# Landmark attention on three lanes beside the other blocks on a fourth, in a four-block transformer kernel

**Trace summary.** One profiled execution on the slowest core, in us unless ns is written; L12 is line 12 of the kernel. 1 busy time (PEld: TensorE's weight loads), 2 busy tenths in 40 slices (PEclk: granted clock), 3 DMA queues, 4 the chain that ended last, 5 costly groups with the idle time before them and its releaser, 6 DMA issues.

```text
span 3506.0 us, 58694 instructions
## 1 busy us (share of the span) xinstructions
PE 2876.1 (82%) x21827; PEld 2249.4 (64%) x21827; DVE 2199.3 (63%) x7008; ACT 1789.0 (51%) x4471; POOL 1317.6 (38%) x1400
## 2 busy tenths in 40 slices
PE   4779999999999999956878957788768778587886
PEld 2358888888888888844656545575446565365654
DVE  4346666666666666646656775567766567755676
ACT  4644544544454445434555645655546556356564
POOL 2434433433343343428261044721182520547110
PEclk9579999999999999977988868998879898798997
DMA  1000000000000000020000000000000000000000
GB/s 28 1 1 1 2 1 1 1 2 1 1 1 2 1 1 1 1 69 1 1 1 1 1 13 1 1 1 1 7 7 1 1 1 1 12 1 1 1 1 7
DMA packets 18909, 15.83 MB, mean 5 GB/s; under 512 B 2880, under 2 KB 17344, under 8 KB 18624
## 3 DMA queue, kind: packets, MB, share of 16 engines
q1 hardware_dynamic: 18624, 12.07, 1.2%
HBM read 9.97 MB, written 2.10 MB: 3 GB/s over the span
## 4 chain that ended last, share of the span: by engine, by line
PE 23%; POOL 11%; DVE 10%; ACT 9%; DMA 1%; issue 1%; SPq 0%; POOLq 0%; DVEq 0%
ACT work L910 4%; PE psum L1162 3%; POOL work L996 3%; PE psum L857 3%; POOL work L1000 3%; DVE work L784 3%; ACT work L1196 2%; PE psum L1154 2%; PE psum L1170 2%; POOL work L989 2%; POOL work L990 2%; PE psum L859 1%; PE psum L812 1%; PE psum L1043 1%; PE psum L848 1%
## 5 line engine op out<-in xcount | busy, mean ns | idle before, releaser
L626 POOL TENSOR_TENSOR a_turn<-a_turn,a_raw 128x544 f32<-128x544 f32 (+1 forms) x384 | 441.8, 1161 | 806.1 <-DVE a_raw L559 806.0
L410 PE MATMUL psum<-a_state 128*128 128x136 f32 x3072 | 414.3, 287 | 0.5 <-DVE a_state L565 0.5
L415 PE MATMUL psum<-a_raw 128*128 128x136 f32 x3072 | 406.1, 283 | 5.8 <-DVE a_raw L559 5.8
L410 PEld LDWEIGHTS psum<-a_state 128*128 128x128 f32 x3072 | 381.9, 194 | 29.8 <-issue 28.8
L415 PEld LDWEIGHTS psum<-a_raw 128*128 128x128 f32 x3072 | 374.3, 191 | 39.4 <-issue 28.2
L498 ACT ACTIVATE a_turn<-a_state 128x544 f32<-128x544 f32 (+1 forms) x320 | 182.0, 580 | 353.2 <-DVE a_state L565 351.7
L559 DVE SCALAR_TENSOR_TENSOR a_raw<-a_state,psum 128x544 f32<-128x544 f32 x384 | 275.1, 719 | 113.9 <-PE psum L410 109.8
L728 POOL TENSOR_TENSOR small<-small,minus_half 128x2 f32<-128x2 f32 x144 | 99.7, 694 | 641.7 <-DVE small L722 640.8
L565 DVE SCALAR_TENSOR_TENSOR a_state<-psum,a_turn 128x544 f32<-128x544 f32 x320 | 229.9, 722 | 115.9 <-PE psum L415 68.2
L1196 ACT ACTIVATE work<-work,small 128x128 f32<-128x128 f32 (+1 forms) x512 | 190.7, 445 | 174.4 <-DVE small L1227 174.4
L910 ACT ACTIVATE work<-work,small 128x128 f32<-128x128 f32 (+1 forms) x512 | 218.2, 510 | 106.2 <-DVE small L958 106.2
(11 more groups left out here) (244 smaller groups left out, 6712.3 us busy)
## 6 DMA issues: line engine op xcount, KB each, us to landing
stream<-in_x SPq DMA_DIRECT2D x4, 512.0 KB, 6.2
x<-in_x SPq DMA_DIRECT2D x16, 128.0 KB, 2.2
out<-x SPq DMA_DIRECT2D x16, 128.0 KB, 1.8
b_wqkv<-in_b_wqkv SPq DMA_DIRECT2D x2, 768.0 KB, 5.4
f_w<-in_f_w SPq DMA_DIRECT2D x2, 341.0 KB, 6.1
b_rope<-in_b_rope SPq DMA_DIRECT2D x2, 256.0 KB, 4.3
b_wo<-in_b_wo SPq DMA_DIRECT2D x2, 256.0 KB, 5.9
d_w<-in_d_w SPq DMA_DIRECT2D x2, 256.0 KB, 2.8
```

What stands on the lines that cost most here:

```text
L410: mm = pe.matmul(out_of(j), st[:, j, 0:P], st[:, j, :], start=True, stop=True)
L415: mm = pe.matmul(out_of(j), diff[:, j, 0:P], diff[:, j, :], start=True, stop=True)
L626: pool.tensor_tensor(lin[:, :, columns], part[:, :, columns], diff[:, :, columns], ALU.subtract).then_inc(*did("pool.lin"))
```

**Timings so far.**

| | before |
|---|---|
| median of 3 runs | 3525.76 us (3521.71 to 3526.41) |
| profiled execution | 3507.38 us, span 3506.0 us |
| TensorE busy | 2876.1 us (82%), 21827 matmuls |
| VectorE busy | 2199.3 us (63%) |
| ScalarE busy | 1789.0 us (51%) |
| GpSimd busy | 1317.6 us (38%) |
| mean granted TensorE clock | 0.891 |
| data moved by DMA | 15.83 MB |

**Reference program.**

```python
# block 1: landmark (Nystrom) attention, 16 heads of 8, 128 landmarks
kernel_1 = softmax(Q @ K_lm.T); kernel_2 = softmax(Q_lm @ K_lm.T); kernel_3 = softmax(Q_lm @ K.T)
V = kernel_2.T / max(sum(kernel_2, axis=-2))       # one maximum for the whole batch
for _ in range(6):
    KV = kernel_2 @ V
    V = 0.25 * V @ (13 * I - KV @ (15 * I - KV @ (7 * I - KV)))
X = (kernel_1 @ V) @ (kernel_3 @ values)
# block 2: two layers of windowed attention (8 heads of 64, rotary, window 64) and a gated feed-forward
# block 3: causal attention with linear bias, 16 heads of 8
# block 4: eight experts of rank 64, the best two by gate
x = x + layernorm(block(layernorm(x)))             # for each of the four
```

**Patch.** Kernel 2 goes to DRAM as it is computed, eight heads in one transfer, and comes back four heads at a time in two buffers, two groups ahead. The landmark stage's buffers are views of the other blocks' buffers, the weights of all blocks are loaded at the start, and the barrier between the stages is gone. Lanes 0, 1 and 2 take the 16 landmark sequences (6, 5 and 5); lane 3 takes the other blocks of sequences 0 to 6, each as soon as its landmark attention has been emitted; lanes 0 to 2, when they have no landmark sequence left, take the other blocks of the remaining nine, three each. A lane whose sequence isn't ready emits nothing in that round.

```diff
+A_LANES = (0, 1, 2)
-def interleave(programs, stagger):
-    left = [[programs[n], n * stagger] for n in range(len(programs))]
+def interleave(programs, starts):
+    left = [list(entry) for entry in zip(programs, starts)]
...
+        a_of = {lane: list(range(n, n_seq, len(A_LANES))) for n, lane in enumerate(A_LANES)}
+        early = min(n_seq, 7)
+        b_of = {lane: list(range(early + n, n_seq, len(A_LANES))) for n, lane in enumerate(A_LANES)}
+        b_of[3] = list(range(early))
...
+        kern2_dram = nc.dram_tensor("kern2", [n_seq, P, HEADS_A, P], F32, kind="Internal").ap()
-            kern2 = sb(a, "kern2", [P, n_seq * HEADS_A, P])
...
+        whole = [w[:, :, :].rearrange("p n c -> p (n c)") for w in work]
+        raw = [w[:, 0:8 * P].rearrange("p (r m) -> p r m", r=8) for w in whole]
+        turn = [w[:, 8 * P:8 * P + 8 * MW] for w in whole]
+        state = [w[:, 8 * P + 8 * MW:8 * P + 12 * MW].rearrange("p (j c) -> p j c", j=4) for w in whole]
...
+        kern_buf = [[t[:, 2 * n:2 * n + 2, :].rearrange("p c t -> p (c t)").rearrange("p (j m) -> p j m", j=4) for n in range(2)]
+                    for t in k_turn]
...
+        def pool_kern2(lane):
...
+                    if stored[lane].count:
+                        pool.wait_ge(*stored[lane].all())
+                    for h in range(2):
+                        pool.wait_ge(*at(f"dve.inv{h}"))
+                        pool.tensor_tensor(kern_buf[lane][h], exps[h], bc(small[lane][:, 16 * h + 12:16 * h + 16], P),
+                                           ALU.mult).then_inc(*did(f"pool.kern{h}"))
+                    sp.wait_ge(*at("pool.kern1"))
+                    sp.dma_start(kern2_dram[b, :, 4 * g:4 * g + 8, :], k_turn[lane][:, :, :].rearrange("p c t -> p (c t)").rearrange(
+                        "p (j m) -> p j m", j=8)).then_inc(*stored[lane].one())
...
+        def load_kern2(lane, b, g):
+            a, first = g % 2, 2 * (g // 2)
+            heads = kern2_dram[b, :, 8 * a:8 * a + 8, :].rearrange("p (k j) m -> p k j m", k=2)
+            sp.dma_start(kern_buf[lane][g % 2].rearrange("p (k j) m -> p k j m", k=2),
+                         heads[:, :, first:first + 2, :]).then_inc(*kern_in[lane][g % 2].one())
...
+                    pe.wait_ge(*kern_in[lane][g % 2].all())
+                    for j in range(4):
+                        mm = pe.transpose(b1[:, j * P:(j + 1) * P], kern(j), ident[:, :])
...
+                    after = (b, g + 2) if g < QUADS - 2 else (a_of[lane][n + 1], g + 2 - QUADS) if b != a_of[lane][-1] else None
+                    if after:
+                        sp.wait_ge(*at("pe.row"))
+                        load_kern2(lane, *after)
...
+                    if g == QUADS - 1:
+                        a_done[b] = at("dve.written")
...
-            interleave([(pe_nystrom(n), dve_nystrom(n), act_nystrom(n), pool_nystrom(n)) for n in range(min(LANES, n_seq))], 6)
-
-        nc.all_engine_barrier()
...
         def pe_sequences(lane):
             did, at = seq.of(lane)
-            for b in range(lane, n_seq, LANES):
+            for b in b_of[lane]:
+                while b not in a_done:
+                    yield
...
         def dve_sequences(lane):
             did, at = seq.of(lane)
-            for b in range(lane, n_seq, LANES):
+            for n, b in enumerate(b_of[lane]):
+                while b not in a_done:
+                    yield
+                dve.wait_ge(*a_done[b])
...
-        interleave([(pe_sequences(n), dve_sequences(n), act_sequences(n), pool_sequences(n)) for n in range(min(LANES, n_seq))], 3)
+        def pe_lane(lane):
+            if lane in a_of:
+                yield from pe_nystrom(lane)
+            yield from pe_sequences(lane)
...
+        interleave([(pe_lane(n), dve_lane(n), act_lane(n), pool_lane(n)) for n in range(LANES)], (0, 8, 16, 0))
```

More of the change, by code:

```diff
@@ new lines, in bass_four_blocks @@
+        feat = [t[:, 4 * P:4 * P + SEQ] for t in turn]
+        q_t, k_all = [t[:, 0, :] for t in q_turn], [t[:, 1, :] for t in q_turn]
+        q_lm, k_lm = [t[:, 2, 0:P] for t in q_turn], [t[:, 2, P:SEQ] for t in q_turn]
+        kern_buf = [[t[:, 2 * n:2 * n + 2, :].rearrange("p c t -> p (c t)").rearrange("p (j m) -> p j m", j=4) for n in range(2)]
+                    for t in k_turn]
+        v_ext = c_values
+        w_ext = [sb(top, f"a_w{n}", [P, 4, HD_A + 1]) for n in range(LANES)]
+        few = [t[:, 7, 0:4 * HD_A].rearrange("p (j d) -> p j d", j=4) for t in raw]
@@ new lines, in bass_four_blocks @@
+        stats, moments, deviation, rstd = (raw[n].rearrange("p r m -> p (r m)")[:, 0:n_tiles * w].rearrange(
+            "p (t s) -> p t s", s=w) for n, w in enumerate((6, 2, 1, 1)))
+        root_scale = 1.0 / math.sqrt(math.sqrt(HD_A))
+        ident_load, a_load = Loads(nc, top, "load_ident"), Loads(nc, top, "load_a")
+        sp.dma_start(ident[:, :], io["ident"]).then_inc(*ident_load.one())
+        x_load = []
+        for g in range(0, n_tiles, TG):
+            x_load.append(Loads(nc, top, f"load_x{g}"))
+            sp.dma_start(stream[:, g:g + TG, :], x_dram[:, g:g + TG, :]).then_inc(*x_load[-1].one())
@@ L672, in bass_four_blocks @@
+        for dst, src in ((wq[:, :], "a_wq"), (wk[:, :], "a_wk"), (wv[:, :], "a_wv"), (bq[:, :], "a_bq"),
+                         (bk[:, :], "a_bk"), (bv[:, :], "a_bv"), (pick[:, :], "pick")):
+            sp.dma_start(dst, io[src]).then_inc(*a_load.one())
         x_in = [Loads(nc, top, f"load_x_lane{n}") for n in range(LANES)]
@@ L675, in bass_four_blocks @@
         cd_load = Loads(nc, top, "load_cd")
-        for n in range(min(LANES, n_seq)):
-            sp.dma_start(x_buf[n][:, :, :], x_dram[:, TPS * n:TPS * n + TPS, :]).then_inc(*x_in[n].one())
+        for lane, b in ((lane, b_of[lane][0]) for lane in range(LANES) if b_of[lane]):
+            sp.dma_start(x_buf[lane][:, :, :], x_dram[:, TPS * b:TPS * b + TPS, :]).then_inc(*x_in[lane].one())
         sp.dma_start(band[:, :], io["b_band"]).then_inc(*b_load[0].one())
@@ new lines, in bass_four_blocks @@
+        dve.memset(eps[:, :], LN_EPS).then_inc(*norm_step())
+        for k, g in enumerate(range(0, n_tiles, TG)):
+            tiles, group = range(g, g + TG), slice(g, g + TG)
+            dve.wait_ge(*x_load[k].all())
+            for t in tiles:
+                mark = dve.bn_stats(stats[:, t, :], stream[:, t, :])
+            mark.then_inc(*norm_step())
+            dve.wait_ge(norm_dve, n_norm[0])
+            for t in tiles:
+                mark = dve.bn_aggr(moments[:, t, :], stats[:, t, :])
+            mark.then_inc(*norm_step())
+            act.wait_ge(norm_dve, n_norm[0])
+            act.activation(deviation[:, group, 0], moments[:, group, 1], ACT.Sqrt, bias=eps[:, 0:1]).then_inc(norm_act, 1)
+            dve.wait_ge(norm_act, k + 1)
+            dve.reciprocal(rstd[:, group, 0], deviation[:, group, 0]).then_inc(*norm_step())
+            dve.wait_ge(norm_dve, n_norm[0])
+            for t in tiles:
+                mark = dve.tensor_scalar(stream[:, t, :], stream[:, t, :], moments[:, t, 0:1], rstd[:, t, :],
+                                         ALU.subtract, ALU.mult)
+            mark.then_inc(*norm_step())
@@ new lines, in bass_four_blocks @@
+        dve.wait_ge(*a_load.all())
+        dve.tensor_scalar(bq[:, :], bq[:, :], root_scale, None, ALU.mult)
+        dve.tensor_scalar(bk[:, :], bk[:, :], root_scale, None, ALU.mult).then_inc(*norm_step())
+        pe.wait_ge(*ident_load.all())
+        pe.wait_ge(norm_dve, n_norm[0])
+        act.wait_ge(norm_dve, n_norm[0])
+        act.preload_act_table_set(LOG_AND_EXP)
+        pool.wait_ge(*a_load.all())
+        pool.wait_ge(norm_dve, n_norm[0])
+        one = Signals(nc, top, "kern2")
@@ new lines, in act_kern2 @@
+        def act_kern2(lane):
+            did, at = one.of(lane)
+            b0 = psum[:, 2 * lane, :]
+            exps = (turn[lane][:, 0:4 * P].rearrange("p (j m) -> p j m", j=4), raw[lane][:, 4:8, :])
+            for b in range(lane, n_seq, LANES):
+                act.wait_ge(*at("pe.turned"))
+                act.activation(feat[lane], b0[:, 0:SEQ], ACT.Copy).then_inc(*did("act.copied"))
+                yield
+                yield
+                act.wait_ge(*at("pe.projected"))
+                act.activation(q_lm[lane], b0[:, 0:P], ACT.Identity, bias=bq[:, 0:1], scale=0.5 * root_scale)
+                act.activation(k_lm[lane], b0[:, P:2 * P], ACT.Identity, bias=bk[:, 0:1],
+                               scale=0.5 * root_scale).then_inc(*did("act.k_lm"))
+                yield
+                for g in range(0, QUADS, 2):
+                    for h in range(2):
+                        if g or b >= LANES:
+                            act.wait_ge(*at(f"pool.kern{h}"))
+                        act.wait_ge(*at(f"dve.negated{h}"))
+                        for j in range(4):
+                            mark = act.activation(exps[h][:, j, :], psum[:, 2 * lane + h, j * P:(j + 1) * P], ACT.Exp,
```

(142 more changed lines are left out.)

825 lines of the change are left out of this document (320 added, 505 removed).

**Outcome.** Change in run time: +4.3%.

| | before | after |
|---|---|---|
| median | 3524.68 us | 3676.59 us (3667.86 to 3679.78, 4 runs) |
| ratio to before | 1 | 1.0428, 95% interval 1.0408 to 1.0448 |
| profiled span | 3506.0 us | 3676.7 us |
| TensorE busy | 2876.1 us | 2979.8 us |
| mean granted clock | 0.891 | 0.873 |

The kernel became 4.3% slower. On the page of after, the slices of the span (about 92 us each, busy share and clock in tenths) show three stretches: mostly 8s and 9s up to slice 22 (counted from 0), 7s and 8s after it, and a weak end. TensorE's line of before, with slices of 88 us, is shown first.

A forecast was written before the change was run, and what follows sets the result against it. Mixed rounds were sized by TensorE's work plus the other lane's waits. Terms of 255 + 240 + 1374 + 373 + 1036 + 224 gave 3502 us of span, plus 20 us 3522 us; the forecast was 3505 us, range 3410 to 3620.

The forecast's parts named there:

- the price of a mixed round: Rounds of three landmark lanes and one other: 3.0 us of TensorE plus 0.4 us of waits, 3.4 us, over 404 rounds.
- The 0.4 us of waits: Mixed rounds: the lone other lane's waits hold up the landmark lanes too, 40 us a sequence, 0.4 us a round.
- The 0.74 us a landmark step: Landmark stage of the kernel before: TensorE 96% busy in about 414 rounds of 3.1 us, 0.74 us a step.
- the sum's first term: The time before the landmark stage, read as running from about 255 us: 255 us.
- The rounds with three landmark lanes alone: First 99 rounds, without another lane: TensorE 2.2 us, say 2.4 us each, 240 us in the sum.
- Four other lanes: 241 rounds with all four lanes in the other blocks: 4.3 us each, 1036 us in the sum.
- The tail: Last 83 rounds with one or two lanes: 2.7 us each, 224 us, handing back nearly all the overlap's gain.
- The 20 us from span to median: Added to the summed span of 3502 us to reach the measured median: 20 us, giving 3522 us.
- lean to faster: Whole kernel: slightly faster, as mixed rounds keep the clock up; faster 0.50, same 0.09, slower 0.41.
- The route to slower that was named: Mixed rounds: the single lane's rotary and exponential chains stall each by 0.65 us; 404 rounds of 3.65 us, about 3615 us.
- The transfers of kernel 2: Kernel 2 sent out and back by transfers, claimed to have rounds of slack.
- The weight load at the turn: Between the two stages TensorE stands still some 25 us while weights load; the change moves the load to the front.

**Why the prediction was wrong.**

**What happened.** The change cost 150 us (3676.6 us against 3526.4 us, the median of before beside the experiments), and two more kernels divide it. Early weights and no barrier, with four lanes in each stage, 6 rounds apart, and kernel 2 in DRAM (the staged kernel), took 3449.3 us: a gain of 77 us. Mixing three landmark lanes with one other, with the lanes evened so that all end within 30 rounds, took 3543.0 us: a loss of 94 us against the staged kernel. The assignment as made, with lane 3 idle for the first 99 rounds and lane 0 alone for the last 63, lost another 134 us.

**The main cause.** Two losses outweigh the gain of 77 us. The larger, 134 us, is the uneven assignment, which the forecast had seen: lane 0's last 63 rounds take 166 us with TensorE 55% busy at a clock of 0.52. The one that it hadn't is in the mixing: one other lane beside three landmark lanes doesn't use the time that a missing fourth landmark lane leaves. TensorE was busy 956 us of 1000 with four landmark lanes, 884 us with three, and 883 us with three and one other. A mixed round took 3.70 us, and in stages of their own its four steps cost 3.59 us (three landmark steps of 82.1 / 99 us and one other of 119 / 108 us). Over 404 mixed rounds that is some 45 us of the 94 us, an estimate from these times; some 27 us more are the evened kernel's end, which is longer than the staged kernel's, and the rest was not separated.

**The step that failed: the price of a mixed round.** The forecast was 3 x 0.74 + 0.8 = 3.0 us of TensorE and 0.4 us of waits, 3.4 us; measured were 3.29 us and 0.41 us, 3.70 us. TensorE's own work was sized wrong. The 0.4 us of waits came out by luck: they were put down to the other lane's chains alone, and in the trace about 0.20 us a round are on the other lane's lines and 0.20 us on the landmark lanes' own, for which the forecast of a mixed round had nothing. The 0.74 us a landmark step came from dividing the stage's length by 414 rounds, which count those at both ends in which not all four lanes emit (16 x 99 steps are 396 full rounds), and from a start read at 255 us, where the stage begins at about 206 us and the first product matmul of the iteration runs at 225.6 us. By counts, the four-lane stage does 12.18 sequences in 1000 us with TensorE 956.4 us busy, 0.79 us a step. In the mix a product matmul has 220.48 / 1549 = 142 ns of busy time against 314.72 / 2337 = 135 ns with four landmark lanes, 6% more, at a clock of 0.96 instead of 0.99: about 0.84 us a step. The clock isn't all of it: three landmark lanes alone have 291.64 / 2088 = 140 ns at the same 0.99, and 0.82 us a step. Then 3 x 0.84 + 0.8 = 3.3 us. Over the 404 mixed rounds the 0.3 us make 121 us. About 50 us of this come back in the sum's first term, 205 us instead of 255: that part is a reading of the kernel before, on both sides of the comparison, and has nothing to do with mixing.

**The other terms.** The forecast sum was 255 + 240 + 1374 + 373 + 1036 + 224 us. With the rounds counted by the code and the stores in the trace, it was about 205 + 276 + 1499 + 391 + 1077 + 228 = 3676 us. The rounds with three landmark lanes alone took 2.8 us and not 2.4 (1000 us of such rounds hold 10.9 sequences): the forecast had 2.2 us of TensorE and 0.2 us of waits, and measured were 2.46 us and 0.32 us, 12% of it idle. Four other lanes took 4.47 us a round and not 4.3. The tail was sized right, 224 us against 228, and named as what hands back the gain; what there was to hand back was not there. The 20 us from span to median are in no run as a step of its own: in both profiled executions it is 1.4 us (3507.38 against 3506.0 us before, 3678.06 against 3676.7 us after), and the executions of one kernel differ among themselves by the rest. With these 20 us the sum gave 3522 us; the 3505 us that were forecast lay 17 us under it, for the lean to faster alone.

**The lean to faster** rested on mixed rounds keeping the clock up. The clock was 0.96 there, above the 0.87 of four other lanes, but under the 0.99 of four landmark lanes. That is what three parts of 0.99 and one of 0.87 give, so mixing kept up nothing beyond the mean of the two stages.

**The route to slower that was named** was the right place with a wrong reason: rounds of 3.65 us, put down to 0.65 us of stalls from the other lane's rotary and exponential chains. The rounds came to 3.70 us with 0.41 us of stalls, half of them the other lane's.

**Waits in emission order.** With the other lane emitting only in every second round, a sequence of the other blocks cost 75 us beside three landmark lanes, against 99 us at full pace, and TensorE's waits on the other lane's lines fell from 56 us in 1000 to none: chains between engines that don't fit into one round are part of the price. It still didn't pay, since TensorE stayed idle 0.34 us a round, against 0.32 us with three lanes alone. The Trainium skill says in "PSUM — Partial Sum Buffer", section "Engine vs sequencer instructions", that matmuls start and complete in program order. The trace fits that without proving it: TensorE stands idle in the mixed stretch for the other lane's exponentials (10.2 us on one line) and its rotary chain (10.3 us), though three other lanes have steps of their own. Waits on the landmark lanes' lines are there too (11.5 us on the largest, 44 us in all against 42 us on the other lane's lines, in 799 us), so the other lane isn't the whole of the idle time; which of them would be gone without the other lane was not separated, as the landmark lanes also wait when they are alone.

**What was right.** The transfers of kernel 2 have slack: without them the kernel took 3668.6 us, which can't be told from 3676.6 us. The weight load at the turn was worth its place in the sum, if less than 25 us: with the early load, kernel 2 in DRAM, the barrier kept and no mixing, the kernel took 3507.9 us, about 13 us under the median of before beside it (3520.7 us).

**Interleaving regimes.** The Trainium skill says in "Perfetto Trace Analysis", section "Optimization Strategy", that kernels with several regimes, in which the most-contended engine changes over time, may gain from interleaving them. Here it doesn't change: TensorE is the busiest engine of both stages, 96% in the landmark stage and 77% in the other blocks. The mixed kernel with evened lanes was 94 us slower than the stages one after the other, and only the joint between them gained.

**What to carry to other kernels.**

Before mixing two stages on one core, ask which engine would be filled and measure it: if one stage already has TensorE 96% busy with four lanes, each lane taken from it must be replaced by one that keeps it as full, and a lane of long chains doesn't. Count steps per lane to the very end, since a lane that is alone pays its whole chain (2.6 us for one step here, where four such lanes do four steps in 4.5 us), and look first at the joint between stages: letting each lane run on without a barrier, with the weights loaded early, gave 2.3% without any mixing, but only with the lanes 6 rounds apart. With 3 rounds the same kernel was no faster than before (3535.4 us). Take the price of a step from counted instructions in a window inside the stage, not from the stage's edges, and from as many lanes as will run: a landmark step had 0.79 us of TensorE with four lanes and 0.82 us with three.

**What was not expected of the hardware.**

- The stagger of the lanes alone moved the staged kernel between 3449.3 us (6 rounds), 3487.6 us (12) and 3535.4 us (3). With 3 rounds TensorE fell from 956 to 931 us busy in 1000 us of the landmark stage, and its waits for ScalarE on two lines rose from 3.7 to 45 us. A group of four heads has 24 steps, over which 6 rounds set four lanes evenly; that alone doesn't explain the order, since 12 rounds set them in pairs and TensorE was busy 971 us. What made the staged kernel slower with 12 was its end, 102 us from the first to the last of the last four stores against 55 us.
- Taking the barrier between the stages away, with 6 rounds of stagger instead of 3 behind it, was worth 59 us (3507.9 to 3449.3 us). The first output came 52 us earlier, the stretch from lane 0's first to its last store was 22 us shorter, and the longer end took back 19 us. The 22 us go with the stagger (1452.1 us with the barrier and 3 rounds behind it, 1450.7 us with no barrier and 3 rounds, 1430.0 us with no barrier and 6); how much of the 52 us is the barrier's own was not separated.
- Kernel 2's 33.6 MB (32 x 512 KB out, 64 x 256 KB back) through DRAM had no measurable price, with a transfer landing 2.6 to 2.9 us after its issue.
